# Both sides' high-part products ahead of one wait, in the first projection of a visit

### What does this kernel compute?

```python
for l in range(L):                                           # L = 2
    m_left = jnp.einsum('bsh,oh->bso', h, W_left[l])
    m_right = jnp.einsum('bsh,oh->bso', h, W_right[l])
    u_left = jnp.einsum('bih,bjh->bij', h, m_left) / temper
    u_right = jnp.einsum('bih,bjh->bij', h, m_right) / temper
    u = u_left * adj_tri + u_left * diag_mask + u_right * jnp.swapaxes(adj_tri, 1, 2)
    delta_exp_u = jnp.exp(u) * adj
    attention = delta_exp_u / (jnp.sum(delta_exp_u, axis=2, keepdims=True) + 1e-10)
    h_lin = jnp.einsum('bsh,oh->bso', h, W_lin[l]) + b_lin[l]
    ctx = jnp.matmul(attention, h_lin)
    h = jax.nn.relu(_layer_norm(ctx, ln_a[l], ln_b[l]))
```

### Which lines change?

For projection 0 of a visit the two calls of `split_product` are replaced by three loops in the same bank: the six products with the high part of h of side 0, then those of side 1, then the wait for the low part, then the three products with the low part of each side. `start` is given on the first product of the bank only, `stop` on the last only. The other projections are as before.

```diff
-                if j < KC:
+                if j == 0:
+
+                    sides = [bank[:, s * GB * S:(s + 1) * GB * S] for s in range(2)]
+                    for s, out in enumerate(sides):
+                        for c in range(KC):
+                            h = h_hi[p][:, c].rearrange("p b s -> p (b s)")
+                            pe.matmul(out, w_hi[:, 3 * l + s, c, 0:P], h, start=(s == 0 and c == 0), stop=False)
+                            pe.matmul(out, w_lo[:, 3 * l + s, c, 0:P], h, start=False, stop=False)
+                    pe.wait_ge(h_ready, v + 1)
+                    for s, out in enumerate(sides):
+                        for c in range(KC):
+                            i = pe.matmul(out, w_hi[:, 3 * l + s, c, 0:P], h_lo[p][:, c].rearrange("p b s -> p (b s)"),
+                                          start=False, stop=(s == 1 and c == KC - 1))
+                elif j < KC:
                     for s in range(2):
...
-                            [h_lo[p][:, c].rearrange("p b s -> p (b s)") for c in range(KC)],
-                            late=(h_ready, v + 1) if j == 0 and s == 0 else None)
+                            [h_lo[p][:, c].rearrange("p b s -> p (b s)") for c in range(KC)])
```

### Where does the old version spend its time?

One profiled execution on the slowest core, in us unless ns is written; L12 is line 12 of the kernel. 1 busy time (PEld: TensorE's weight loads), 2 busy tenths in 40 slices (PEclk: granted clock), 3 DMA queues, 4 the chain that ended last, 5 costly groups with the idle time before them and its releaser, 6 DMA issues. The chain is left out here.

```text
span 2937.0 us, 67539 instructions
## 1 busy us (share of the span) xinstructions
PE 2855.7 (97%) x21632; PEld 2754.0 (94%) x21632; DVE 2404.7 (82%) x5899; ACT 1924.0 (66%) x4968; POOL 1470.8 (50%) x1446
## 2 busy tenths in 40 slices
PE   8999999999998999999999997999999998999997
PEld 7999999999998999999999997898898997999997
DVE  5887887887887887888788788788888886899998
ACT  4444444444445667667667665888888887777776
POOL 1323323323323554554554553556656555777776
PEclk9999999999999999999999998999999999999998
DMA  5111011011012011011011011111111111222221
GB/s 174 37 43 43 29 43 43 29 43 43 29 44 70 28 38 36 25 39 36 25 39 36 25 38 31 58 50 43 44 50 38 50 50 38 66 62 70 67 62 58
DMA packets 124413, 137.39 MB, mean 47 GB/s; under 512 B 8128, under 2 KB 124352, under 8 KB 124352
## 3 DMA queue, kind: packets, MB, share of 16 engines
q1 hardware_dynamic: 124352, 136.62, 15.2%
HBM read 82.06 MB, written 54.53 MB: 47 GB/s over the span
## 5 line engine op out<-in xcount | busy, mean ns | idle before, releaser
L294 PE MATMUL g_pj<-w_hi,g_h_hi 128*128 128x384 f32 x2112 | 730.0, 346 | 5.2 <-DVE g_h_lo L1249 3.1
L294 PE MATMUL g_pj<-w_hi,g_h_lo 128*128 128x384 f32 x2112 | 712.3, 337 | 0.0
L294 PE MATMUL g_pj<-w_lo,g_h_hi 128*128 128x384 f32 x2112 | 483.5, 337 | 0.0
L294 PEld LDWEIGHTS g_pj<-w_hi,g_h_hi 128*128 128x128 f32 x2112 | 399.0, 189 | 9.2 <-DVE g_h_lo L1249 3.4
L294 PEld LDWEIGHTS g_pj<-w_hi,g_h_lo 128*128 128x128 f32 x2112 | 399.4, 189 | 0.0
L294 PEld LDWEIGHTS g_pj<-w_lo,g_h_hi 128*128 128x128 f32 x2112 | 378.5, 188 | 0.0
L1043 POOL TENSOR_TENSOR g_own<-g_vself,g_bself 128x384 f32<-128x384 f32 x192 | 192.9, 1013 | 217.8 <-ACT g_bself L1121 156.9
L1735 ACT ACTIVATE mh_e_s<-mh_a_s,mh_nb 128x128 f32<-128x128 f32 x768 | 297.0, 394 | 1.6 <-DVE mh_nb L1829 1.6
L294 PE MATMUL g_pj<-g_h_hi,w_hi 128*128 128x256 f32 x1152 | 289.3, 281 | 1.8 <-ACT g_h_hi L528 1.8
L294 PE MATMUL g_pj<-g_h_hi,w_lo 128*128 128x256 f32 x1152 | 288.9, 280 | 0.0
L1115 ACT ACTIVATE g_v_hi<-g_pj 128x384 fp32r<-128x384 f32 x384 | 184.3, 484 | 110.9 <-PE g_pj L294 109.7
(11 more groups left out here) (207 smaller groups left out, 8185.2 us busy)
## 6 DMA issues: line engine op xcount, KB each, us to landing
x<-o SPq DMA_DIRECT2D x96, 384.0 KB, 2.8
xin<-x SPq DMA_DIRECT2D x96, 384.0 KB, 3.6
xin<-in_x SPq DMA_DIRECT2D x32, 384.0 KB, 3.6
out_x<-o SPq DMA_DIRECT2D x32, 384.0 KB, 2.8
adjin<-in_adj SPq DMA_DIRECT2D x64, 128.0 KB, 3.3
adjin<-adj_t SPq DMA_DIRECT2D x64, 128.0 KB, 3.3
adj_t<-g_adj_t SPq DMA_DIRECT2D x32, 128.0 KB, 2.9
raw<-in_L_gnn_W_left SPq DMA_DIRECT2D x3, 576.0 KB, 4.7
```

What stands on the lines that cost most here:

```text
L294: last = pe.matmul(out, a, b, start=(first and i == 0), stop=(close and i == len(products) - 1))
```

### How fast was the old version?

| | |
|---|---|
| median of 3 runs | 2942.09 us (2941.46 to 2942.94) |
| the profiled execution | 2938.71 us, its span 2937.0 us |
| TensorE matmul busy | 2855.7 us, 97% of the span |
| TensorE weight load busy | 2754.0 us, 94% |
| VectorE busy | 2404.7 us, 82% |
| ScalarE busy | 1924.0 us, 66% |
| GpSimd busy | 1470.8 us, 50% |

### Faster or slower?

Run time stayed within half a per cent, down by 0.33%.

| | before | after |
|---|---|---|
| median | 2941.46 us (7 runs, 2940.43 to 2942.94) | 2932.47 us (7 runs, 2930.57 to 2932.68) |
| the profiled execution | 2938.71 us, span 2937.0 us | 2930.57 us, span 2928.9 us |
| second phase's first transposes (L1449, after: L1461) | start at 904.0 us | start at 893.9 us |
| TensorE matmul busy | 2855.7 us | 2845.1 us |

The ratio is 0.9967, with a 95% interval of 0.9957 to 0.9977.

What follows compares the result with a forecast made beforehand. The tensor engine was taken to bound the first stage; removing 3.7 us of its stalls at the wait for the low part of h, with nothing given back, takes 2942.1 to 2938.4 us, range 2936.0 to 2942.4.

Steps and rivals of the forecast that it cites:

- What bounds the kernel there: First stage, 30 to 890 us: tensor engine busy 857.17 of 860.00 us, so only its idle time or fewer products save.
- The stall is bigger than its mark says: One visit's wait for the low part of h: nine products take 1.32 us, not 1.05; stall 0.27 us, not 0.19.
- The stalls are in 14 visits by the list of waits, 15 at most; 3.7 us: Waits for the low part of h: 2.6 us listed in 14 of 64 visits; over 15, 4.0 at most, 3.7 counted.
- The discount from 4.0 to 3.7 for shorter waits: Saving over 15 visits: 4.0 us at most, counted as 3.7 because the shorter waits cost less.
- After the change the wait finds the low part ready: First projection: the wait stands six products, 0.70 us, later, so the low part of h should be ready every visit.
- Nothing is given back at the next wait: Wait for the low part of v, met at 474.08, load at 474.42: 0.34 us of slack takes up 0.27.
- The strongest way to a slower time: Three changes of bank halves instead of one, 0.16 us per added change: 20 us lost, 2962 us; slower given 0.04.

### Why was the prediction wrong in its size?

The main cause of the measured gain: in the kernel before, the low part of h, which VectorE makes, came too late in 63 of the 64 visits, not in 14. TensorE's weight loads stood at the wait behind the first six products of a visit for 0.20, 0.24, 0.16 and 0.07 us in the four kinds of visit (means of rounds 2 to 15: its first projection, 18 products, took 2.39, 2.43, 2.35 and 2.26 us, and 2.19 in all four after the change). With six more products ahead of the wait it finds the low part ready, and the first projections of the 64 visits take 9.83 us less in all; the medians differ by 9.0 us, where runs of one kernel scatter by over 2. With the wait alone put back behind the sixth product and the new order kept, the kernel took 2941.69 us, against 2940.40 for the kernel before beside it.

Point by point:

- *What bounds the kernel there: TensorE, busy for 857.17 of 860.00 us, so that only idle time or fewer products could help.* TensorE does set the pace, and the saving passed to the end. The saving was idle time too, but idle time inside the time shown as busy: matmuls are shown 0.28 us long and follow each other by 0.117, so their shown times overlap, and no gap appears between them even in the visits that lost 0.24 us. Over 400 us of full rounds TensorE's matmuls are shown busy for 400.00 us before and after, 2998 and 3035 of them.
- *The stall is bigger than its mark says: 0.27 us instead of 0.19.* The direction was right, and the size nearly: visits of that kind gave back 0.24 us.
- *The stalls are in 14 visits by the list of waits, 15 at most; 3.7 us.* This is the step that failed: it counted 14 or 15 stalled visits, there were 63, and the first projections gave 9.83 us in place of 3.7. The number of visits was taken from the profile's list of waits, and the list holds only stalls that leave enough idle time between two weight loads: 0.19 us was listed, 0.14 was not. (The discount from 4.0 to 3.7 for shorter waits had no row either: the 14 listed waits are alike, 2.6 us in all.) The same reading that corrected one visit, spacing instead of idle time, was not carried to the visits that had no mark. Made in the listed kind of visit alone, the change gave 3.5 us (2936.89 against 2940.40 us), about the size that was forecast for the whole; the other three kinds held the rest.
- *After the change the wait finds the low part ready.* Right: in a visit of the second kind, after the change, it is done at 467.01 us and the load of its first product starts at 467.51.
- *Nothing is given back at the next wait, for the low part of v, which has 0.34 us of slack.* Right nearly: in full rounds the rest of a visit after its first projection became longer by 0.02 us at most. The load at 474.42 us, which the prediction calls the last one ahead of that wait, is the first one behind it; the slack is the same 0.34, and after the change 0.12 of it is left (the low part of v is done at 468.59 us, that load starts at 468.71).
- *The strongest way to a slower time, a cost for each change between the halves of the bank.* It did not come. The changed order runs at 0.12 us per load across the halves (466.69 to 466.81 us), and the new order with the wait in its old place took 0.9999 of the time of the kernel before (0.9990 to 1.0008).

The first phase ended 10.1 us earlier, and the profiled spans differ by 8.1. What follows the first phase took 2033.0 us in the profile before and 2035.0 after; in the three further runs, with the wait put back, with one more wait that is already met, and with the change in one kind of visit alone, it took 2037.2, 2034.9 and 2033.2. None of these kernels differs in that part. The 2 us lie within that scatter, and its cause stays open.

The Trainium skill, in "Perfetto Trace Analysis", section "Per-instruction lifecycle: what the profiler-reported window actually captures", says that the wait for a semaphore and its propagation fall outside the window that a profile reports for an instruction. The trace agrees for the weight loads: with the wait in its old place, the loads on either side of a stall (472.30 and 472.67 us) are shown 0.19 us long like the others, so neither the stall nor the 0.05 us between the end of the subtraction and the next load stands in their durations. The same page, section "Optimization Strategy", advises to find the gaps between slices on the busiest engine and what they wait for. Here a measurement sets a limit to that: in the kernel before, the fourth kind of visit loses 0.07 us behind a gap of 0.02 us between weight loads (499.66 plus 0.19 to 499.87), and matmuls show no gap at all.

### What carries over to other kernels?

Where instructions of an engine are shown longer than the distance between them, read the distance from one start to the next against the undisturbed distance, at every place of the same code. Here the matmuls' busy time showed none of the stalls of 0.07 to 0.24 us, and the list of waits held 14 of 63. A stall found in one kind of visit is a reason to measure the others before multiplying. Where a late operand feeds only some products of a group, put every product that doesn't read it ahead of the wait, and size the gain as producer's end, plus what the signal takes, less the old place of the wait: here 0.07 to 0.24 us in 63 visits.

### What did the runs show of the hardware that was not expected?

A weight load that waited for VectorE's semaphore started 0.053 to 0.055 us behind the end of the VectorE instruction, alike in all four kinds of visit of the kernel before. A wait that had already been met, set between two products of a stream, left the distance of their weight loads at 0.12 us. Two halves of one PSUM bank, accumulated in turns with `start` on the bank's first product alone, ran at the same distance, 0.12 us, as one half at a time.
